# Second inverse transform: gelu writes into the image store itself, and the affine pass moves one set ahead

## What was changed

The gelu writes to `m.a` instead of to the ring, and the forward transform and the statistics read it there. The ring, GpSimd's copy and the semaphores `saved` and `gstat` go. The gelu of set `b` now waits until GpSimd has added `x` to set `b`, and no longer for the readers of a ring slot. The affine pass of set 0 stands ahead of the loop, and behind the gelu of set `b` comes the affine pass of set `b + 1`, which waits for VectorE's linear pass of that set, as both use `m.b`.

```diff
-        m.ust = shared[:, :].rearrange("p (s t w) -> p s t w", s=2, t=GRP)
...
                     pool.tensor_tensor(images(m.b, b), images(m.b, b), images(m.a, b), ALU.add).then_inc(s.added, 1)
-                    pool.wait_ge(s.added, b + 1)
-                    pool.wait_ge(s.ready, b + 1)
-                    pool.tensor_copy(images(m.a, b), m.ust[:, b % 2, 0:width(b)]).then_inc(s.saved, 1)
...
-                    mm = pe.matmul(m.ps[6 + b % 2][:, i * FM:i * FM + FM], m.ust[:, b % 2, i, :], m.dft17,
+                    mm = pe.matmul(m.ps[6 + b % 2][:, i * FM:i * FM + FM], images(m.a, b)[:, i, :], m.dft17,
...
             half(0)
             half(1)
+            if kind == 'mix1':
+                act.wait_ge(s.lin, 1)
+                affine(0)
...
                 if kind == 'mix1':
                     act.wait_ge(s.used, b + 1)
-                    if b >= 2:
-                        act.wait_ge(s.forward, b - 1)
-                        act.wait_ge(s.saved, b - 1)
-                        act.wait_ge(s.gstat, b - 1)
-                    act.activation(m.ust[:, b % 2, 0:width(b)], spread(m.tmp[:, b % 2], width(b)), ACT.Gelu).then_inc(s.ready, 1)
-                    affine(b)
+                    act.wait_ge(s.added, b + 1)
+                    act.activation(images(m.a, b), spread(m.tmp[:, b % 2], width(b)), ACT.Gelu).then_inc(s.ready, 1)
+                    if b + 1 < len(sets):
+                        act.wait_ge(s.lin, b + 2)
+                        affine(b + 1)
...
-                    e = vec.bn_stats(m.stat[:, img, :], m.ust[:, b % 2, i, :])
-                e.then_inc(s.gstat, 1)
+                    vec.bn_stats(m.stat[:, img, :], m.a[:, img, :])
```

More of the change, by code:

```diff
@@ L1179, in stage_inverse @@
     s = semaphores(nc, held, "inverse_" + kind, "in0 in1 in2 in3 v sized rooted total scaled turned high low first bhigh "
-                   "blow rows used lin ready saved forward copied halved weights cleared algebra affine added gstat partly "
+                   "blow rows used lin ready forward copied halved weights cleared algebra affine added partly "
                    "varied rooted_rows factored prepared")
```

## The program it belongs to

```python
def fno_layer(x, spec_w, skip_w, skip_b, out_shape, norm=None, act=None):
    xs = fourier_resample(conv1x1(x, skip_w, skip_b), out_shape)
    xf = spectral_conv(x, spec_w, out_shape)
    if norm is not None:
        xf = instance_norm(xf, *norm)
    y = xf + xs
    return act(y) if act is not None else y
...
attn = instance_norm(attn + tokens, attn_norm_g, attn_norm_b)
m = instance_norm(attn, norm2_g, norm2_b)
m = fno_layer(m, mixer_w1, ..., norm=(mixer_norm_g1, mixer_norm_b1), act=_gelu)
m = fno_layer(m, mixer_w2, ..., norm=(mixer_norm_g2, mixer_norm_b2))
out = instance_norm(m, mixer_out_g, mixer_out_b) + attn
...
x = x + _L0_conv_ref(_gn(x), ...)
```

## Baseline

| what | value |
| --- | --- |
| time, median of 3 runs | 2205.46 us (2202.23 to 2206.1) |
| profiled execution, its own time | 2208.43 us |
| its span | 2206.5 us |
| stretch 326 to 444 us: TensorE, VectorE busy | 101.93, 96.05 us |
| the same: ScalarE, GpSimd busy | 77.96, 60.46 us |
| the same: granted TensorE clock | 0.51 |
| gelu, L1425, 128x512, 30 times | 630 ns each |
| affine pass, L1396, one image, 128 times | 478 ns each |
| GpSimd's addition, L1279, 128x512, 30 times | 1268 ns each |
| GpSimd's copy, L1282, 128x512, 30 times | 612 ns each |

### Its profile

The page is one execution under the profiler, slowest core; times in us unless marked ns, Lnnn a source line. Parts: engine busy times, 40 slices in busy tenths (PEclk is TensorE's granted clock), DMA queues, the critical chain, the costliest instruction groups (busy, mean ns, idle before and its releaser), DMA issues. The chain is left out here.

```text
span 2206.5 us, 30117 instructions
## 1 busy us (share of the span) xinstructions
PE 1999.9 (91%) x10118; PEld 1011.6 (46%) x10118; DVE 1869.2 (85%) x3491; ACT 1616.5 (73%) x2292; POOL 692.0 (31%) x677
## 2 busy tenths in 40 slices
PE   7765758956799999999999999999999999998988
PEld 7632336633344444444444444444444444433433
DVE  4768788879779888898999888999988999898786
ACT  1445226646688888888888888888887878876877
POOL 1026404527402112021342120442200232023988
PEclk7577655556899999999999999999999999999999
DMA  9102642000100000000100000001000001203411
GB/s 313 28 24 123 183 106 68 1 1 6 29 1 20 1 10 10 1 11 1 29 20 11 10 10 1 17 18 25 10 20 20 6 20 36 56 20 67 92 39 53
DMA packets 189278, 83.73 MB, mean 38 GB/s; under 512 B 118707, under 2 KB 186547, under 8 KB 187588
## 3 DMA queue, kind: packets, MB, share of 16 engines
q1 hardware_dynamic: 182868, 79.70, 14.1%
q10 hardware_dynamic: 6256, 2.11, 0.4%
HBM read 37.18 MB, written 24.39 MB: 28 GB/s over the span
## 5 line engine op out<-in xcount | busy, mean ns | idle before, releaser
L2081 ACT ACTIVATE inner<-banks,key_bias,maps 128x1024 f32<-128x1024 f32 x512 | 615.8, 1203 | 180.6 <-PE banks L1920 174.2
L2260 DVE TENSOR_TENSOR weights_low<-weights,weights_high 128x1024 f16<-128x1024 f32 x512 | 697.0, 1361 | 17.1
L2088 ACT ACTIVATE weights<-inner 128x1024 f32<-128x1024 f32 x512 | 541.1, 1057 | 55.1 <-DVE weights_low L2260 40.0
L2256 DVE CAST weights_high<-weights 128x1024 f16<-128x1024 f32 x512 | 390.5, 763 | 122.3 <-ACT weights L2088 102.6
L1920 PE MATMUL banks<-queries_high,keys_high 128*128 128x512 f16 x1024 | 305.1, 380 | 4.7 <-ACT inner L2081 4.2
L1935 PE MATMUL banks<-weights_high,tokens_high 128*128 128x512 f16 x1024 | 305.2, 380 | 4.1 <-DVE weights_high L2256 3.6
L1935 PE MATMUL banks<-weights_low,tokens_high 128*128 128x512 f16 x1024 | 304.8, 379 | 3.5 <-DVE weights_low L2260 3.3
L1920 PE MATMUL banks<-queries_high,keys_low 128*128 128x512 f16 x1024 | 305.5, 380 | 0.0
L1920 PE MATMUL banks<-queries_low,keys_high 128*128 128x512 f16 x1024 | 305.5, 380 | 0.0
L1935 PE MATMUL banks<-weights_high,tokens_low 128*128 128x512 f16 x1024 | 304.9, 379 | 0.0
L2357 POOL CAST sums_high<-sums 128x512 f16<-128x512 f32 x30 | 34.7, 1156 | 719.8 <-ACT sums L2068 700.7
(11 more groups left out here) (628 smaller groups left out, 3043.6 us busy)
## 6 DMA issues: line engine op xcount, KB each, us to landing
images_b<-in_x SPq DMA_DIRECT2D x32, 256.0 KB, 9.1
images_a<-in_x SPq DMA_DIRECT2D x8, 1024.0 KB, 10.0
mixed_scratch<-images_a SPq DMA_DIRECT2D x4, 2048.0 KB, 14.8
result<-group_result SPq DMA_DIRECT2D x32, 256.0 KB, 2.3
images_b<-mixed_scratch SPq DMA_DIRECT2D x10, 768.0 KB, 5.0
images_a<-in_x SPq DMA_DIRECT2D x10, 768.0 KB, 9.6
normed_scratch<-expert_weights_and_spill SPq DMA_DIRECT2D x56, 128.0 KB, 2.1
mixer_weights<-in_L_conv_mixer_w SPq DMA_DIRECT2D x4, 272.0 KB, 6.2
```

The lines of the kernel that those rows point to most:

```text
L2081: act.activation(m.inner[:, t % 2, :], m.pair[t % 2], ACT.Exp, scale=m.fs[:, 1:2], bias=m.kb[:, c // QN % 2, k:k + 1]).then_inc(s.inner, 1)
L2088: act.activation(m.wt[:, t % 2, :], m.inner[:, t % 2, :], ACT.Exp).then_inc(s.outer, 1)
L2256: vec.tensor_copy(m.wH[:, t % DEEP, :], m.wt[:, t % 2, :]).then_inc(s.high, 1)
L2260: vec.tensor_tensor(m.wL[:, t % DEEP, :], m.wt[:, t % 2, :], m.wH[:, t % DEEP, :], ALU.subtract)\
```

## Timing with the edit

Slower: a run takes 0.77% more time than it did.

| what | before | after |
| --- | --- | --- |
| median (lowest to highest), 4 runs each | 2204.39 us (2202.23 to 2206.1) | 2223.52 us (2219.93 to 2226.0) |
| span of the profiled execution | 2206.5 us | 2223.9 us |

The ratio is 1.0077, 95% interval 1.0059 to 1.0096: 17.0 us slower (0.0077 x 2204.39), with 13.0 to 21.2 us as its interval.

The account below looks back on a forecast made before the run. The prediction took the gelu's wait for GpSimd's addition to bound short steps at 3.65 us, formerly set by VectorE: 12.6 us plus about 3 us, less 2.2 us, is 13.4 us more, giving 2218.9 us, range 2210 to 2223 us.

Parts of the forecast that it names:

- short step: Second inverse transform: two of every three gelu-to-gelu steps, about 2.95 us each, said to be set by VectorE.
- The ring: Second inverse transform: gelu, affine pass, GpSimd's addition and next gelu in a closed chain, 3.65 us a step.
- The long step holds the ring: Every third step, at 5.54 us, already has room for the 3.65 us chain, so the new wait adds nothing there.
- Why the long step got shorter: Removing GpSimd's copies speeds the linear pass beside them (1.40 us, alone 1.10 us): about 0.25 us off each long step.
- What set the short steps before: VectorE sets the two steps of 5.90 us together; ScalarE's and GpSimd's work fits beside it.
- The sum: Second inverse transform: 12.6 us plus about 3 us, less 2.2 us, is 13.4 us more; nothing behind takes it up.
- nine pairs of short steps: Two short steps take 7.3 us in place of 5.90 us, 1.4 us more; nine times, 12.6 us.
- the first pair and the narrow sets at the end: Steps outside the nine threes, slowed by the same wait chain: about 3 us more.
- nine long steps: About 0.25 us off the linear pass in each, 2.2 us less in all.
- The range: Predicted total time 2218.9 us, within 2210 to 2223 us; chance of slower by over 0.2% 0.88.
- The way to the other side: If the addition overlaps more, 33 linear passes each save 0.3 us: about 2197 us; faster by over 0.2% had chance 0.06.

## Review

### Why the prediction was right, and where its account fell short

The main cause of the loss is one wait. The gelu now overwrites in place what GpSimd's addition reads, so it waits for that addition; the addition waits for ScalarE's affine pass over the same set; and that pass stands on ScalarE behind the gelu of the set before. Gelu, affine pass, addition and next gelu make a ring of 3.67 us, where a short step had taken 2.95 us. With that wait alone added to a kernel that already made its affine passes a set ahead, and kept its scratch ring and copies, the time went from 2208.01 to 2223.07 us; the change itself costs 17.0 us.

- **The ring.** It was forecast at 3.65 us from the affine pass (1.63 us) and the addition (1.27 us) behind the start of a gelu, and measured at 3.66 to 3.68 us in every short step of full width. Adding `x` to two of the four images of a set alone cut the addition by 0.55 us: short steps fell by 0.54 us, and the time to 2210.95 us. Right.
- **The long step holds the ring.** Every third step goes through ScalarE's copies and VectorE's linear pass and sum. The forecast left it as it was but for 0.25 us off a linear pass; it went from 5.54 to 5.24 us. The size was right.
- **Why the long step got shorter.** The forecast gave it to the removal of GpSimd's copies. This step failed in its reason: with the copies kept and only the affine pass moved ahead, the long step was 5.24 us too. Before, a copy came behind an addition that itself came behind the affine pass after the gelu, and so ran beside VectorE's linear pass, which took 1.40 us; with the affine pass a set ahead the copy comes right behind the gelu, and the linear pass of the long step takes 1.11 us. Leaving the copies out as well took only 1.6 us more off the whole chain of gelus.
- **What set the short steps before.** The forecast named VectorE. This step failed too, without harm to the sum, as 2.95 us was read off the trace. In both short steps the gelu came 0.08 or 0.09 us after TensorE's forward transform of the set two before, whose slot of the scratch ring it overwrites; VectorE's sum had ended 0.44 and 0.14 us before the gelu. This is read from end times, and TensorE's are modelled. No run took away this wait alone.
- **The sum.** First to last gelu grew by 13.18 us, and the forecast's terms for it held: nine pairs of short steps gave 13.0 us (12.6 forecast), the first pair and the narrow sets at the end 2.9 us (about 3), and nine long steps took 2.7 us off (2.2). The term that was missing is the wait ahead of the first gelu, put at nothing. From ScalarE's last cast to the first gelu it took 2.75 us more: 1.48 us of it are the first addition and its handoff, which nothing overlaps, and 1.27 us are the load of gelu's table. The load used to pass while ScalarE waited for VectorE; now it stands behind the affine pass of set 0. The kernel with the affine pass ahead and no wait for the addition shows the two apart: 4.74 us from cast to gelu, against 3.47 us before and 6.22 us after. The end of the stage gave 0.53 us back.
- **The rest.** In the profiled execution after, another 1.46 us stand at the start of the stage, ahead of the casts, under a lower granted clock, and 0.42 us before it. I don't count them to the change. From the memset to the end of the casts it was 11.44 us before and 12.90 us after, but also 12.91 us in the kernel with only the affine pass moved, which is as fast as the one before, and 11.40 us in the kernel with the new wait, ring and copies. From there to the end of the stage the change costs 15.4 us, and the wait alone 15.8 us over the kernel with the affine pass moved; both lie inside the interval of 13.0 to 21.2 us.
- **The range.** The forecast of 2218.9 us was 4.6 us below the measured median of 2223.52 us, which lies 0.5 us above the range's upper end of 2223 us. By the ratio of 1.0077 to the 2205.46 us that the forecast started from it is 2222.4 us, inside the range. So the range held only narrowly, and what used it up was the start of the stage.
- **The way to the other side.** Had the ring been shorter than VectorE's step, each of 33 linear passes was to save 0.3 us, for about 2197 us (by 0.3 us each it would be 2195.6 us). With the affine pass ahead, no wait for the addition and no copies (so that the activated images never reach their store) the time was 2203.27 us, 0.17% under the kernel before, and not all of that lies in the stage. The linear passes did get shorter, but in the short steps they weren't on the path, as the gelu waited for the forward transform. That kernel still had the scratch ring with its wait for the forward transform, which the change had taken out; what the change would give without its new wait and without the ring's was not run.

### What to carry to other kernels

A copy on an engine with time to spare can be what keeps two chains apart: before writing in place, follow who still reads the place, on which engine that reader's own input is made, and whether that input stands behind the very instruction that is to wait. Sum that ring and compare it with the step of the engine that sets the pace. Where the pace has steps of several lengths, the ring costs its excess in the short ones alone, and long ones don't give it back. To break such a ring, the input might be made two steps ahead, or the reader be given a place of its own; neither was tried on the changed kernel. And before an engine is said to set the pace, compare the end times of everything that an instruction waits for: the bracket of the profile named VectorE in steps in which TensorE's transform ended last.

### What the runs showed of the hardware

VectorE's linear pass, four instructions from SBUF to SBUF, took 1.10 to 1.12 us alone and, in the steady steps of these traces, 1.37 to 1.56 us beside a GpSimd copy of 0.61 us. In the kernel with the affine pass ahead, where the median of one such instruction is 0.34 us, one that started with a copy took 0.70 us:

```profile
384.90 0.70 DVE L1463 TENSOR_SCALAR modes<-images_b,transposed 128x128 f32<-128x128 f32 x1
384.91 0.61 POOL L1282 COPY images_a<-ow_stats_and_image_stage 128x512 f32<-128x512 f32 x1 [0.25 <-ACT ow_stats_and_image_stage L1428]
```

The whole pass then took 1.47 us, so that instruction was held for about 0.36 us, while the copy kept its 0.61 us. The Trainium skill, SBUF — State Buffer, in "SBUF: two separate sides", calls the pair of SBUF ports that the two engines share "an exclusive lock, not a bandwidth split". By that rule one of the two waits until the other is done, and is not merely slowed. The trace agrees: VectorE's instruction ended at 385.60 us, 0.08 us behind the copy's end at 385.52 us. The starts of the two are 0.01 us apart, too close to tell which came first.

Where the table load fell went with the waits ahead of the first gelu. With one wait, in the kernel before, the load ran at once and the gelu waited behind it (320.68 and 324.13 us); with two waits, on VectorE's sum and on GpSimd's addition, it ran only when the addition had ended (load at 327.46 us, addition until 327.38 us), and so it did in the two other kernels with both waits. The load took 1.28 us in each trace, and with the affine pass ahead the gelu came 1.29 us after the load's start. The Trainium skill, ScalarE: Activation LUTs, in "What ACT_TABLE_LOAD costs", gives about 1283 ns for the load and another 1380 ns for a drain. The trace agrees on the load; no such drain stands between affine pass, load and gelu here (322.42 + 1.65 = 324.07, load at 324.09, gelu at 325.38).
